# Weighted one-hots of a group of 16 edge tiles: 4 VectorE instructions on 8 tiles each in place of 16 on one tile

## The chip, the core and the metric

One core of a Trainium2 chip runs the whole program. The metric is device time in microseconds (us), the median of several runs. The engines are called as the profile calls them: PE is TensorE (PEld its weight loads), DVE is VectorE, ACT is ScalarE, POOL is GpSimd, SP is SyncE. A line such as L1215 is a line of the kernel before.

## The reference

A graph network on 12,500 nodes with 128 features and 212,500 edges, sorted by destination. Four residual layers follow each other; each normalises the nodes, gathers a row for every edge, and sums the rows per destination. Cut to what the kernel's gather passes compute:

```python
h = relu(layernorm(x))
# layer 0 (twice): mean over (destination, relation) of h[src], times w_rel, plus root
# layer 1: hr = h @ weight[r];  segment_sum(hr[rel_type, src] * norm, dst)
# layer 2 (twice): segment_sum(h[src], dst) / degree, times Wl, plus h @ Wr
# layer 3: segment_sum(h[src] * filter(edge_attr) * weight, dst), then two dense layers
x = x + layer(h)
```

So in every pass each destination receives a weighted sum of gathered rows: with 1/count of its relation, with the edge's own weight, or with 1/degree.

## The kernel before

The edges are cut into tiles of 128 and groups of 16 tiles (`GROUP`), 104 groups in all. The program alternates dense stages over the nodes, which write a table to DRAM, with passes over the edges. Pass 0 counts. **Passes 1 to 5 are the gather passes**: pass 1 (`LOOKUP`) and passes 2 to 5 (`PLAIN`). Pass 6 (`FILTER`) is built differently. In the profiled execution the first gathers of passes 1 to 5 start at 1135, 3906, 6578, 9199.5 and 11,723 us, and pass 5 ends by 14,250 us.

In a gather pass a group goes through five engines:

- **ACT** (`stage`, L692 to L700) copies the group's table rows, destinations and weights into small staging tiles, two banks by turns. It waits until PE is through with the group two before (`group_mm`).
- **POOL** (`gather`, L633) starts 16 indirect DMAs, one per tile, each fetching 128 rows of 512 bytes from the table into a bank of `rows` (the one bank is `rows`, the other lies in `scratch`). It waits for ACT's staging and for `group_mm` of the group two before, since that one's rows lie in the same bank.
- **DVE** (`gather_group` in the vector block) makes 16 one-hot matrices of 128x128, one per tile (`hot`: one bank in `tab_s`, the other in `scratch`). An element is the edge's weight where the edge's destination, counted from the start of a window, equals the column, and 0 elsewhere. The column numbers 0 to 127 (iota) lie in PSUM, `ps[7]`. In passes 2 to 5 the line is L1215: one `tensor_scalar` per tile does the compare and the multiply. The helper `one_hots` issues four of them and counts `hot_ready` up by one after the fourth, so that the sixteen come as four quads q = 0 to 3.
- **PE** (`gathered_products`, L840) multiplies, for each quad, four gathered tiles with their one-hots into a PSUM bank. It waits for `hot_ready` and for the quad's rows (`row_in`). After the last it counts `group_mm`.
- **DVE** adds the four windows to the accumulator (`add_group`, L1171), for the group before the current one, after the current one's one-hots.

Two passes do more on DVE. In pass 2 each group first runs 16 instructions with an accumulator (`weigh`, L1185) that find the degree weights. In pass 5 (`finds_dest`) each quad of one-hots is followed by four instructions with an accumulator (L1223) that compare the quad's sources pair by pair; two small ones at the group's end (L1237, L1240) write the result, and the next group's work waits for them (`dup_step`).

The order on each engine is that of the program; `walk` runs two groups in one loop iteration, one per bank.

Of the kernel before, what the change touches and what calls it, by code (L numbers as in the profile page):

```python
# [23 lines left out]
ALU = mybir.AluOpType  # L24
# [4 lines left out]
P = 128  # L29
GROUP = 16  # L30
QUAD = 4
SB = 4 * P
EPS = 1e-5
BANK = 512
# [29 lines left out]
def build(nc, d, out, n_nodes, n_edges):  # L64
# [41 lines left out]
    with ExitStack() as ctx:  # L106
# [3 lines left out]
        def sem(name):  # L110
            return ctx.enter_context(nc.semaphore(name))
# [140 lines left out]
        row_in = [[sem(f"row_in{b}{q}") for q in range(4)] for b in range(2)]  # L252
        rw_staged = sem("rw_staged")
        hot_ready = sem("hot_ready")
        mm_done = sem("mm_done")
        group_mm = sem("group_mm")
        type_ready = sem("type_ready")
# [766 lines left out]
        def _(dve):  # L1024
# [57 lines left out]
            reps = reps_of(dve)  # L1082
# [44 lines left out]
            def run_pass(pn):  # L1127
# [8 lines left out]
                with dve.Fori(0, reps) as r:  # L1136
                    set_windows(pn, r)
                    def one_hots(q, hot_of):

                        for j in range(QUAD):  # L1140
                            i = hot_of(QUAD * q + j)
                        i.then_inc(hot_ready, 1)
# [30 lines left out]
                    def gather_group(g, bank, i, first, last):  # L1173
# [36 lines left out]
                        for q in range(4):  # L1210
                            if kind == LOOKUP:
                                dve.wait_ge(look_mm, here * 2 + (q // 2 + 3))
                                weigh(q, lambda j: ps[2 + q][:, j * P:(j + 1) * P], lambda u: hot[:, u, :], hot_ready)
                            else:
                                one_hots(q, lambda u: dve.tensor_scalar(hot[:, u, :], ps[7][:, 0:P], rw[:, 0, u:u + 1],  # L1215
                                                                        rw[:, 1, u:u + 1], ALU.is_equal, ALU.mult))
                            if finds_dest:

                                dve.wait_ge(src_in[q], quads * 4 + 16)
                                dve.wait_ge(pair_step, quads + (q + 3))  # L1220
                                for j in range(QUAD):
                                    u = QUAD * q + j
                                    i = dve.scalar_tensor_tensor(  # L1223
                                        out=pairs[:, q % 2 * QUAD + j, :], in0=src_row[:, q, j * P:(j + 1) * P],
                                        scalar=src_st[:, bank, u:u + 1], in1=lower[:], op0=ALU.is_equal, op1=ALU.mult,
                                        accum_out=dup[:, 0, u:u + 1])
                                i.then_inc(pair_step, 1)
# [233 lines left out]
```

## Time and profile before

| | us |
|---|---|
| median of 3 runs | 18061.7 (18060.14 to 18072.1) |
| the profiled execution | 18053.9 |
| its span, first to last instruction | 18052.2 |
| POOL busy | 10775.8 (60%) |
| PE busy | 8070.6 (45%) |
| DVE busy | 6968.7 (39%) |
| L1215 in all, 6656 instructions | 1131.1 + 1117.1 |
| gathers L633 in all, 8320 | 3965.1 + 3966.0 |

The page says what share of the span each engine is busy; the timeline shows instructions in order of time, merged where alike, with the idle time before them and what ended it; the lines view groups instructions by line. "issue" is idle time in which an engine waits for nothing that the profile shows, and "remote" a releaser it cannot name. Equal waits of POOL for ACT or PE at the start of a group are called stops below.

### The profile page before, as it was taken

What the parts mean: (1) busy time and instruction counts of PE and PEld (TensorE: products, weight loads), DVE (VectorE), ACT (ScalarE), POOL (GpSimd) and SP (SyncE); (2) the same over time, 40 slices, a digit from 0 to 9 for tenths busy, and PEclk for the clock granted to TensorE, in tenths of its full rate; (3) what the DMA queues carried; (4) which work ended last, traced back from release to release, by engine and by line L of the source; (5) the groups of instructions that cost most, each with busy time, mean ns of one, the idle gap of its engine ahead of it and who ended that gap; (6) DMA issues with size and microseconds to landing.
All of it is one profiled execution on the core that took longest, in us unless ns stands there. A gap on an engine that the chain in (4) does not pass through costs nothing.

```text
span 18052.2 us, 179436 instructions
## 1 busy us (share of the span) xinstructions
PE 8070.6 (45%) x36107; PEld 6389.5 (35%) x36108; DVE 6968.7 (39%) x28429; ACT 3051.8 (17%) x6469; POOL 10775.8 (60%) x10307
## 2 busy tenths in 40 slices
PE   2463333362222243333343333433323477777777
PEld 1233333332222233333333333322222355555555
DVE  7632222234444442222232222244445434444443
ACT  0132222220000020000010000100000144444443
POOL 0046666636666636666546666566666358888882
PEclk6575555685555575555565555555555567777785
DMA  2143333341111131111121111233333256667665
GB/s 89 53 162 88 88 88 88 83 161 44 44 44 45 44 101 45 45 46 45 48 64 46 45 46 45 52 85 87 85 85 87 71 102 118 118 118 118 118 118 122
DMA packets 1043036, 1436.88 MB, mean 80 GB/s; under 512 B 208285, under 2 KB 644148, under 8 KB 1042956
## 3 DMA queue, kind: packets, MB, share of 16 engines
q0 software_dynamic: 552016, 851.84, 22.2%
q1 hardware_dynamic: 490984, 584.65, 11.5%
q8 instruction: 11, 0.18, 0.0%
q14 instruction: 25, 0.20, 0.0%
HBM read 1101.27 MB, written 334.40 MB: 80 GB/s over the span
## 4 chain that ended last, share of the span: by engine, by line
another core or an unknown queue 30%; DVE 23%; issue 20%; DMA 10%; PE 7%; POOL 6%; DVEq 2%; ACT 2%; ACTq 0%; POOLq 0%; SPq 0%
DMA agg_dram<-acc,sum_row 8%; POOL agg_dram L619 5%; DVE scratch L1215 5%; DVE tab_s L1215 5%; DVE xn_h L1223 3%; DVE xs L1185 3%; DVE acc L1171 2%; PE ps L1010 2%; PE ps L968 1%; DVE tab_s L1157 1%; DVE tab_s L1185 1%; DVE scratch L1185 1%; DMA table_dram<-tab_s 1%; DVEq L345 1%
## 5 line engine op out<-in xcount | busy, mean ns | idle before, releaser
L633 POOL DMA_INDIRECT scratch<-table_dram,row_st x4160 | 3965.1, 953 | 2208.4 <-issue 1274.8
L633 POOL DMA_INDIRECT rows<-table_dram,row_st x4160 | 3966.0, 953 | 2165.8 <-issue 1248.1
L840 PE MATMUL ps<-scratch 128*128 128x128 f32 x8320 | 2028.1, 415 | 3919.1 <-DMA scratch<-table_dram,row_st 1292.0
L840 PE MATMUL ps<-tab_s,rows 128*128 128x128 f32 x8320 | 1989.5, 410 | 3673.9 <-DMA rows<-table_dram,row_st 1429.8
L840 PEld LDWEIGHTS ps<-scratch 128*128 128x128 f32 x8320 | 1767.4, 310 | 4157.9 <-issue 2916.4
L840 PEld LDWEIGHTS ps<-tab_s,rows 128*128 128x128 f32 x8320 | 1740.7, 306 | 3904.2 <-issue 2810.5
L619 POOL DMA_INDIRECT agg_dram<-acc,sum_row x1664 | 2642.4, 1588 | 532.9 <-issue 387.0
L1171 DVE TENSOR_TENSOR acc<-ps,acc 128x128 f32 x2080 | 608.4, 292 | 4843.0 <-remote 4410.0
L692 ACT ACTIVATE row_st<-row_i 128x16 int32 (+1 forms) x520 | 111.4, 214 | 10015.5 <-remote 8169.5
L1215 DVE TENSOR_SCALAR scratch<-ps,rw_st 128x128 f32<-128x128 f32 x3328 | 1131.1, 403 | 454.7 <-issue 419.3
L1215 DVE TENSOR_SCALAR tab_s<-ps,rw_st 128x128 f32<-128x128 f32 x3328 | 1117.1, 402 | 261.1 <-issue 233.4
L826 PE MATMUL ps<-scratch,tab_s 128*128 128x128 f32 x3328 | 670.4, 365 | 838.4 <-DVE scratch L1308 806.4
L826 PEld LDWEIGHTS ps<-scratch,tab_s 128*128 128x128 f32 x3328 | 589.9, 266 | 896.3 <-issue 895.7
L599 POOL DMA_DIRECT2D table_dram<-tab_s x200 | 106.6, 533 | 1185.6 <-ACT tab_s L766 962.3
L1185 DVE SCALAR_TENSOR_TENSOR xs<-iota,rw_st,ps 128x128 f32<-128x128 f32 x1664 | 479.5, 344 | 608.6 <-remote 421.3
L1223 DVE SCALAR_TENSOR_TENSOR xn_h<-scratch,src_st,lower 128x128 f32<-128x128 int32 x1664 | 508.3, 347 | 362.5 <-issue 362.1
L1302 DVE COPY sum_row<-etype 128x4 int32 x416 | 83.1, 200 | 1461.5 <-POOLq L618 1408.9
L929 PE MATMUL ps<-scratch,acc 128*128 128x128 f32 x3328 | 590.7, 337 | 9.6 <-issue 5.1
L929 PEld LDWEIGHTS ps<-scratch,acc 128*128 128x128 f32 x3328 | 557.9, 253 | 16.5 <-issue 16.3
L881 PE MATMUL ps<-scratch,wfilt 20*128 20x512 f32 x836 | 546.6, 737 | 32.9 <-DMA scratch<-in_feat 25.7
L602 POOL DMA_DIRECT2D table_dram<-tab_s x100 | 75.5, 755 | 794.8 <-ACT tab_s L766 615.9
L889 PEld LDWEIGHTS ps<-wfilt,scratch 128*128 128x128 f32 x3336 | 505.4, 217 | 15.4
(193 smaller groups left out, 10976.7 us busy)
## 6 DMA issues: line engine op xcount, KB each, us to landing
scratch<-in_src_row SPq DMA_DIRECT2D x832, 256.0 KB
table_dram<-tab_s POOLq DMA_DIRECT2D x200, 640.0 KB, 3.2
scratch<-type_dram SPq DMA_DIRECT2D x416, 256.0 KB
scratch<-in_dst_row SPq DMA_DIRECT2D x416, 256.0 KB
rows<-table_dram,row_st POOLq DMA_INDIRECT x4160
scratch<-table_dram,row_st POOLq DMA_INDIRECT x4160
scratch<-table_dram SPq DMA_DIRECT2D x416, 64.0 KB
agg_dram<-acc,sum_row POOLq DMA_INDIRECT x1664
```

The costliest lines, as they stand in the source:

```text
L619: pool.indirect_dma_start(agg_dram[j], bass.IndirectOffsetOnAxis(ap=sum_row[:, QUAD * q + j:QUAD * q + j + 1], axis=0), sums[:, q, j * P:( ...
L633: pool.indirect_dma_start(row_banks[bank][:, u, :], None, table_dram[p["rels"]], bass.IndirectOffsetOnAxis(ap=row_st[:, bank, u:u + 1], ax ...
L826: mm = pe.matmul(o, lhs[:, u, :], rhs[:, u, :], start=j == 0 or not summed, stop=j == QUAD - 1 or not summed)
L840: mm = pe.matmul(ps[bank][:, q * P:(q + 1) * P], rows[:, u, :], hot[:, u, :], start=u % QUAD == 0, stop=u % QUAD == QUAD - 1)
L881: pe.matmul(ps[4][:], wfilt1[:], feat[:, q, :], start=True, stop=True).then_inc(f1_mm, 1)
L889: mm = pe.matmul(ps[6 + b][:, j * P:(j + 1) * P], f_buf[:, 2, b, j * P:(j + 1) * P], W["wfilt2"][:], start=False, stop=j == QUAD - 1)
L929: mm = pe.matmul(ps[5][:, j * P:(j + 1) * P], hotT[:, q % 2, j * P:(j + 1) * P], nodes[:, q % 2, :], start=True, stop=True)
L1010: pe.matmul(ps[3 + c % 4][:, 0:cut[1] - cut[0]], hT[:, j * P:(j + 1) * P], W[p["table"]][:, cut[0]:cut[1]], start=True, stop=True).then_in ...
L1171: dve.tensor_tensor(window, ps[bank][:, q * P:(q + 1) * P], window, ALU.add).then_inc(add_done, 1)
L1185: i = dve.scalar_tensor_tensor(out=out(u), in0=iota[:], scalar=rw[:, 0, u:u + 1], in1=looked_up(j), op0=ALU.is_equal, op1=ALU.mult, accum_ ...
L1215: one_hots(q, lambda u: dve.tensor_scalar(hot[:, u, :], ps[7][:, 0:P], rw[:, 0, u:u + 1], rw[:, 1, u:u + 1], ALU.is_equal, ALU.mult))
L1223: i = dve.scalar_tensor_tensor(out=pairs[:, q % 2 * QUAD + j, :], in0=src_row[:, q, j * P:(j + 1) * P], scalar=src_st[:, bank, u:u + 1], i ...
```

## The change

In passes 2 to 5, at the first quad of a group, DVE now issues four `tensor_tensor` instructions on 8 tiles (8 x 128 elements per partition): two compares of the iota, repeated over 8 tiles, with the destinations, repeated over 128 columns, and then two multiplies of `hot` in place with the weights, repeated over 128 columns. Each compare counts a new semaphore `hot_step`, and multiply k waits for compare k. Each multiply counts `hot_ready` up by two, so that PE learns of two quads at once. Quads 1 to 3 issue no one-hots. In pass 5 all one-hots of a group thus come ahead of its pair compares. Pass 1, pass 0, pass 6 and all other engines' code stay as they are.

```diff
+HALF = GROUP // 2
...
+        hot_step = sem("hot_step")
...
-                            else:
-                                one_hots(q, lambda u: dve.tensor_scalar(hot[:, u, :], ps[7][:, 0:P], rw[:, 0, u:u + 1],
-                                                                        rw[:, 1, u:u + 1], ALU.is_equal, ALU.mult))
+                            elif q == 0:
+                                halves = [slice(k * HALF, (k + 1) * HALF) for k in range(2)]
+                                for half_of in halves:
+                                    dve.tensor_tensor(hot[:, half_of, :],
+                                                      ps[7][:, 0:P].unsqueeze(1).broadcast_to([P, HALF, P]),
+                                                      rw[:, 0, half_of].unsqueeze(2).broadcast_to([P, HALF, P]), ALU.is_equal
+                                                      ).then_inc(hot_step, 1)
+                                for k, half_of in enumerate(halves):
+                                    dve.wait_ge(hot_step, dve.snap((reps * (pn - 2) + r) * ngroups + g) * 2 + (k + 1))
+                                    dve.tensor_tensor(hot[:, half_of, :], hot[:, half_of, :],
+                                                      rw[:, 1, half_of].unsqueeze(2).broadcast_to([P, HALF, P]), ALU.mult
+                                                      ).then_inc(hot_ready, 2)
```

## Rows read from the trace of the kernel before

**Rows 1.** The page, span and part 1: busy us (share), instructions of each engine.
```profile
span 18052.2 us, 179436 instructions
...
PE 8070.6 (45%) x36107; PEld 6389.5 (35%) x36108; DVE 6968.7 (39%) x28429; ACT 3051.8 (17%) x6469; POOL 10775.8 (60%) x10307
```
**Rows 2.** Gathers of passes 3 and 5, lines view: busy, mean ns, idle, releasers.
```profile
L633 POOL DMA_INDIRECT scratch<-table_dram,row_st x832 | 791.4, 951 | 412.2 <-issue 256.3 <-ACT row_st L692 80.5 <-PE ps L840 75.4
L633 POOL DMA_INDIRECT rows<-table_dram,row_st x832 | 791.3, 951 | 424.4 <-issue 251.5 <-PE ps L840 113.7 <-ACT row_st L692 59.2
...
L633 POOL DMA_INDIRECT rows<-table_dram,row_st x832 | 800.4, 962 | 466.5 <-issue 249.7 <-ACT row_st L692 216.8
L633 POOL DMA_INDIRECT scratch<-table_dram,row_st x832 | 799.6, 961 | 467.3 <-issue 250.5 <-ACT row_st L692 216.8
```
**Rows 3.** Timeline of pass 3, one stop: start, length, engine, line, idle before.
```profile
7131.28 2.05 PE L840 MATMUL ps<-scratch 128*128 128x128 f32 x8 [2.90 <-DMA scratch<-table_dram,row_st]
7148.76 0.95 POOL L633 DMA_INDIRECT rows<-table_dram,row_st  x1 [0.30 <-issue]
7154.92 0.22 ACT L692 ACTIVATE row_st<-row_i 128x16 int32 x1 [45.02 <-remote]
7155.97 0.95 POOL L633 DMA_INDIRECT scratch<-table_dram,row_st  x1 [6.25 <-PE ps L840]
```
**Rows 4.** Timeline of pass 3, one-hots and first products after that stop.
```profile
7156.94 5.19 DVE L1215 TENSOR_SCALAR scratch<-ps,rw_st 128x128 f32<-128x128 f32 x16 [0.43 <-issue]
7162.30 2.08 PE L840 MATMUL ps<-scratch 128*128 128x128 f32 x8 [6.78 <-DMA scratch<-table_dram,row_st]
```
**Rows 5.** Timeline of pass 5, one cycle of three groups, all engines.
```profile
12553.88 0.29 DVE L1171 TENSOR_TENSOR acc<-ps,acc 128x128 f32 x1 [2.73 <-issue]
12564.84 0.95 POOL L633 DMA_INDIRECT scratch<-table_dram,row_st  x1 [3.60 <-ACT row_st L692]
12573.46 1.37 DVE L1215 TENSOR_SCALAR scratch<-ps,rw_st 128x128 f32<-128x128 f32 x4 [0.78 <-issue]
12577.55 0.41 DVE L1215 TENSOR_SCALAR scratch<-ps,rw_st 128x128 f32<-128x128 f32 x1 [0.99 <-issue]
12583.89 0.95 POOL L633 DMA_INDIRECT scratch<-table_dram,row_st  x1 [0.30 <-issue]
12604.11 0.95 POOL L633 DMA_INDIRECT rows<-table_dram,row_st  x1 [0.30 <-issue]
12609.08 0.73 DVE L1215 TENSOR_SCALAR scratch<-ps,rw_st 128x128 f32<-128x128 f32 x2 [0.29 <-issue]
12609.88 2.08 PE L840 MATMUL ps<-scratch 128*128 128x128 f32 x8 [3.58 <-DVE scratch L1215]
12613.22 0.95 POOL L633 DMA_INDIRECT scratch<-table_dram,row_st  x1 [8.15 <-ACT row_st L692]
```
**Rows 6.** Timeline of pass 2, POOL: the longest stop of a cycle of four groups.
```profile
4775.16 0.95 POOL L633 DMA_INDIRECT scratch<-table_dram,row_st  x1 [6.53 <-ACT row_st L692]
```
**Rows 7.** Lines view by form: TENSOR_TENSOR of other sizes and places.
```profile
L1055 DVE TENSOR_TENSOR acc<-acc,etype 128x1280 f32<-128x1280 f32 x13 | 19.4, 1492 | 0.5
...
L1255 DVE TENSOR_TENSOR scratch<-scratch 128x512 f32<-128x512 f32 x418 | 287.5, 688 | 224.7 <-ACT scratch L661 161.2 <-issue 61.0 <-PE ps L889 1.0
...
L1367 DVE TENSOR_TENSOR xn_h<-ps,xs 128x512 f32<-128x512 f32 x100 | 69.2, 692 | 459.4 <-PE ps L968 452.0 <-DMA xs<-in_x 7.4
```
**Rows 8.** Windows of passes 3 and 5: us, busy us (count) of PE, PEld, DVE, ACT, POOL.
```profile
6578.00:8979.40 2401.40, 890.11 (x3320) 751.40 (x3320) 653.93 (x2071) 43.59 (x306) 1582.73 (x1664) 0.51 0.18 45
...
11722.90:14250.00 2527.10, 794.41 (x3304) 687.39 (x3304) 1226.95 (x5570) 89.67 (x514) 1599.99 (x1664) 0.54 0.33 86
```
**Rows 9.** Pair compares of pass 5 (lines); gathers' shortest, median and longest ns (source L633).
```profile
L1223 DVE SCALAR_TENSOR_TENSOR xn_h<-scratch,src_st,lower 128x128 f32<-128x128 int32 x1652 | 504.8, 347 | 362.5 <-issue 362.1
...
L633 POOL DMA_INDIRECT rows<-table_dram,row_st x4160: 946/952/1126, 1135.0 to 14219.7; - x199
```
**Rows 10.** Timeline of pass 4, POOL: two edges of a run of three groups.
```profile
9656.42 0.95 POOL L633 DMA_INDIRECT rows<-table_dram,row_st  x1 [0.30 <-issue]
...
9684.74 0.95 POOL L633 DMA_INDIRECT scratch<-table_dram,row_st  x1 [8.53 <-ACT row_st L692]
```

## Prediction, made before the changed kernel was run

> **What bounds the kernel now.** I read the page first, then the five gather passes one by one, then one cycle of a pass in the timeline. On the page POOL is the busiest engine with 60%, and DVE, the engine that the change relieves, stands at 39% [rows 1]: so the question is when POOL waits for DVE. In the gather passes POOL starts one gather every 0.95 + 0.30 us = 1.26 us [rows 3], so a group of 16 takes 20.1 us, and 104 groups 2092 us. Pass 3 takes 2401 us and pass 5 takes 2527 us [rows 8]. What is left over is stops: idle time of POOL put down to ACT or PE, 80.5 + 75.4 + 113.7 + 59.2 = 329 us in pass 3 and 2 x 216.8 = 434 us in pass 5 [rows 2]. Only these stops can shrink; the 2092 us per pass belong to POOL and the change leaves them alone.
>
> What makes a stop is seen in pass 3 [rows 3]. POOL runs two groups without a break and then stands for 6.25 us. It waits for the count `group_mm` of the group two before. PE began that group's last quad at 7131.28 and needs 2.05 us for it, yet ACT, which waits for the same count, moves only at 7154.92, some 21 us later and 6 us after POOL's last gather began. So the count arrives late, and it arrives when POOL has stopped. I can't say from the trace why; I take it as a fact of these passes: after two groups without a break POOL stands about 6.25 us. DVE has no part in it. Its sixteen one-hots begin 0.97 us after POOL and take 5.19 us, and PE's first quad waits for its rows, not for them [rows 4].
>
> Pass 5 shows a second fact [rows 5]. Its cycle is three groups: a stop of 3.60 us, two groups, a stop of 8.15 us, one group. The DVE begins the one-hots of the group in question at 12573.46, four of them in 1.37 us. From 12577.55 on single instructions come about 1.4 or 0.7 us apart, with the gap put down to "issue"; the last one-hots of the same group begin at 12609.08, over 35 us after the first, because twelve one-hots and the pair compares of three quads lie in between, each at that slow pace. PE's last quad begins at 12609.88, released by DVE, though the group's last gather was started at 12583.89. Here DVE does set the end of a stop: POOL's next gather is at 12613.22.
>
> **The change part by part.** First the instructions themselves. Sixteen `tensor_scalar` take 5.19 us together [rows 4]. A `tensor_tensor` on 1280 elements with a repeated operand takes 1492 ns, one on 512 elements 688 ns in SBUF and 692 ns with an operand in PSUM [rows 7]. The slope is (1492 - 688) / 768 = 1.047 ns per element, so 1024 elements cost 688 + 512 x 1.047 = 1224 ns, in PSUM or not, and four 4.9 us. DVE thus gains 0.3 us per group where it runs at full pace, none of it on a path that ends a stop in passes 3 and 4. Against this the Trainium skill (VectorE: DVE Perf Modes, "The TRN2 errata") prices a VectorE instruction at 58 cycles plus its elements from SBUF and 120 plus its elements from PSUM at 0.96 GHz. By that page, an estimate, sixteen old ones cost 4.13 us and the four new ones 4.64 us, so the change would lose half a microsecond of DVE per group. The row of 5.19 us decides for the old ones.
>
> The first quad is ready later: after three instructions (two compares, one multiply), 3 x 1.22 = 3.7 us, in place of 1.37 us. In pass 3 that is 7156.94 + 3.7 = 7160.6, and PE starts at 7162.30 for its rows' sake [rows 4]: 1.7 us of cover, cost nothing. If the cover were gone, the price would be at most 2.3 us per two groups. The added wait of each multiply for its compare costs little at full pace, since the second compare lies in between. In a slow stretch a wait of DVE for its own count can cost 2.73 us, as between two adds of the same group [rows 5]; behind it are queued the multiplies, and in pass 5 the pair compares, and only PE waits for them. Two such waits are 5.5 us, still far from 35 us, so I take nothing for them.
>
> **Pass 5.** 104 groups are about 35 cycles of three. Of 434 us of stops, 35 x 3.60 = 126 us are short ones, which leaves 308 / 35 = 8.8 us for a long one. With the change the group's one-hots are four instructions at the head: begun at 12573.46, done by 12578.4, at worst by 12584. PE then takes each quad as its rows land, shortly after 12583.89, and DVE is late no more. What is late next is the count itself, as in pass 3. I take 6.25 us for the long stop: its two groups run without a break, as those of pass 3 do, and DVE's pair compares remain. Gain 35 x (8.8 - 6.25) = 89 us. Bounds: nothing, and 35 x (8.8 - 3.6) = 182 us if the long stop falls to the short one's size.
>
> **Pass 2.** A cycle of four groups (26 in the pass) has one long stop of 6.53 us [rows 6]. To 6.25 it gains 26 x 0.28 = 7 us, which I take; the lower bound is 26 x (6.53 - 3.6) = 76 us.
>
> **Passes 3 and 4.** Nothing. Bound: if fewer DVE instructions let the count through sooner, POOL runs three groups and then stands for 8.53 us, as at one place of pass 4 [rows 10]; 8.53 / 3 = 2.84 us per group in place of 6.25 / 2 = 3.13, over 208 groups 59 us.
>
> **What it may cost POOL.** The two multiplies read both tensors from SBUF; the old instruction read one tensor from PSUM. The pair compares of pass 5 also read two tensors from SBUF, and there the gathers are longer: POOL is busy 1599.99 us against 1582.73 us in pass 3 [rows 8]. That is 17.3 us beside 1652 compares of 347 ns [rows 9], 573 us, or 3%. The new multiplies are 2 x 416 = 832 of 1.22 us, 1018 us in all; 3% is 31 us, and I take it. Upper bound: the longest gather is 1126 - 952 = 174 ns over the median, half of a compare's length [rows 9]; half of 1018 us is 509 us. Lower bound 0.
>
> The sum: -89 - 7 + 0 + 31 = -65 us, against the profiled execution's 18053.9 us (span 18052.2 plus 1.7 around it), which lies 7.8 us under the median of the runs. 17,989 there is **17,997 us** on the scale of the median.
>
> **The rivals.**
>
> A. The count itself comes sooner. In the slow stretch of pass 5 instructions seem to be let through one at a time, every 0.7 us; if PE's products and DVE's instructions share these turns, twelve fewer per group help all four passes. All lower bounds: 182 + 76 + 59 = 317 us, no cost at POOL: 17,745 us. For it: the pace is the same on both sides. Against it: in pass 3 DVE has run dry long before the stop, which comes all the same.
>
> B. The long stops of pass 5 don't shrink, because the pair compares, not the one-hots, keep DVE late: 32 instructions remain in a group at the slow pace, and the adds, the next group's staging and its one-hots stand behind them. Then only POOL's 31 us are left: 18,093 us, within 0.2%. That the four instructions come out slower than 1.22 us each, so that the change does not relieve DVE, ends here too.
>
> C. Slower: the multiplies hold POOL up. Place: every gather that is started while a multiply runs, in the busy runs of all four passes. Price: half of the multiplies' time, 509 us, less the 96 us gained: 18,475 us. It decides once more than 9% of their time lands on POOL (96 of 1018), three times what the compares of pass 5 show. A rule of the Trainium skill (SBUF — State Buffer, "Who interferes with whom") stands beside it: a VectorE instruction with two SBUF inputs shares a read interface with a GpSimd instruction that reads SBUF, and the later one waits for the whole of the earlier. A gather reads its offsets from SBUF, so by that rule a multiply could hold one back for its full length. The rows of the compares agree in kind (gathers lengthen beside them), at 3% of the time and not at all of it.
>
> **How the numbers follow.** This kernel's measurement tells about 0.2% (36 us) from no change: faster means under 18,026 us, slower over 18,098. The forecast (own range 17,900 to 18,025) has a chance of 0.46, A 0.16, B 0.23, C 0.15. Faster is forecast and A, 0.62; same is B, 0.23; slower is C, 0.15. The range runs from A's 17,745 to just above B's, 18,100, and leaves out C.
>
> **What would show it.** The 16 one-hots of a group become four instructions of about 1.2 us, 4.9 us together. In pass 5 PE's quads follow each other as rows land, the long stops are near 6.25 us, and POOL's idle for ACT and PE falls from 434 to about 345 us; passes 3 and 4 keep theirs. The gathers' mean stays within 20 ns of 951. A mean near 1000 would speak for C, 434 us unchanged for B, stops in passes 3 and 4 that come after three groups for A. The prediction is wrong if the four cost over 6 us, or if PE's first quad in pass 3 comes to wait for DVE.

## The result, and the profile after

The changed kernel takes **17,862.7 us** (median of 6 runs, 17,857.0 to 17,882.8) beside 18,060.9 us for the kernel before: a ratio of 0.989, 95% interval 0.9877 to 0.9902. The forecast of 17,997 us had the sign right and was short by nearly two thirds: -65 us were forecast on the scale of the profiled execution, and that execution became 178.3 us shorter (span 17,873.9 against 18,052.2). The time lies below the forecast's own range (17,900 to 18,025) and inside the whole range, which took in rival A.

The page after, span and part 1, and the costliest groups that answer to [rows 1, 2]. Lines are those of the changed kernel: L635 is L633 before, L694 is L692, L842 is L840; L1219 are the compares and L1225 the multiplies.

```profile
span 17873.9 us, 176108 instructions
...
PE 8191.0 (46%) x36107; PEld 6483.0 (36%) x36108; DVE 6665.8 (37%) x23437; ACT 3049.8 (17%) x6469; POOL 11006.6 (62%) x10307
...
L635 POOL DMA_INDIRECT rows<-table_dram,row_st x4160 | 4069.1, 978 | 2064.9 <-issue 1253.6
L635 POOL DMA_INDIRECT scratch<-table_dram,row_st x4160 | 4096.8, 985 | 1900.2 <-issue 1252.3
```

DVE lost 303 us of work and 4992 instructions. POOL, the busiest engine, got *busier* by 231 us, and the program is faster all the same. Both are seen pass by pass in the windows of passes 2 to 5 after (columns as in [rows 8]: stretch, us, busy us and count of PE, PEld, DVE, ACT, POOL, then clock, DMA share, GB/s; from the first gather to 1 us after the last):

```profile
3905.90:6332.30 2426.40, 783.35 (x3704) 701.55 (x3704) 1105.45 (x4243) 43.59 (x306) 1658.30 (x1664) 0.57 0.18 45
6561.30:8946.90 2385.60, 884.41 (x3320) 756.04 (x3320) 598.07 (x828) 43.56 (x306) 1625.85 (x1664) 0.51 0.18 46
9167.40:11551.70 2384.30, 880.30 (x3320) 755.74 (x3320) 598.00 (x828) 43.57 (x306) 1626.12 (x1664) 0.51 0.18 46
11673.30:14082.30 2409.00, 854.68 (x3320) 738.89 (x3320) 1133.42 (x4358) 89.45 (x514) 1672.62 (x1664) 0.51 0.34 90
```

The same windows of passes 2 and 4 of the kernel before (3 and 5 are [rows 8]):

```profile
3906.00:6356.10 2450.10, 709.66 (x3708) 662.82 (x3709) 1198.12 (x5499) 43.57 (x306) 1582.75 (x1664) 0.59 0.18 45
9199.50:11598.90 2399.40, 886.74 (x3320) 752.23 (x3320) 653.99 (x2071) 43.57 (x306) 1582.67 (x1664) 0.50 0.18 45
```

So pass 2 lost 23.7 us, pass 3 15.8, pass 4 15.1 and pass 5 118.1, together 172.7. POOL's busy time in the four rose by 75.6 + 43.1 + 43.5 + 72.6 = 234.8 us. What fell is the stops. After the change, lines view, gathers of pass 3 and then of pass 5:

```profile
L635 POOL DMA_INDIRECT scratch<-table_dram,row_st x832 | 823.0, 989 | 384.4 <-issue 249.7 <-ACT row_st L694 134.7
L635 POOL DMA_INDIRECT rows<-table_dram,row_st x832 | 802.9, 965 | 393.3 <-issue 250.8 <-ACT row_st L694 142.5
...
L635 POOL DMA_INDIRECT rows<-table_dram,row_st x832 | 842.2, 1012 | 367.0 <-issue 256.6 <-ACT row_st L694 84.1 <-PE ps L842 26.3
L635 POOL DMA_INDIRECT scratch<-table_dram,row_st x832 | 830.4, 998 | 376.0 <-issue 250.9 <-ACT row_st L694 66.0 <-PE ps L842 59.1
```

Idle for ACT or PE is 277 us in pass 3 (329 before) and 236 us in pass 5 (434 before). The waits of PE that the trace puts down to the one-hots are 6.0 us in all of pass 3; in pass 5 they fall from 437 us (163 waits) to 157 us (21 waits).

One start of a group in pass 5 shows both sides (timeline, columns as in [rows 3]):

```profile
12417.46 0.95 POOL L635 DMA_INDIRECT rows<-table_dram,row_st  x1 [5.99 <-ACT row_st L694]
...
12418.85 2.35 DVE L1219 TENSOR_TENSOR tab_s<-ps,rw_st 128x1024 f32<-128x1024 f32 x2 [0.35 <-DVE etype L1251]
...
12421.12 2.35 DVE L1225 TENSOR_TENSOR tab_s<-tab_s,rw_st 128x1024 f32<-128x1024 f32 x2
12421.22 1.94 POOL L635 DMA_INDIRECT rows<-table_dram,row_st  x1 [0.30 <-issue]
...
12424.82 2.08 PE L842 MATMUL ps<-tab_s,rows 128*128 128x128 f32 x8 [5.98 <-DMA rows<-table_dram,row_st]
```

All one-hots are made in 2 x 2.35 us (one row holds both compares, the next both multiplies); PE's first quad waits for rows, not for them; the stop ahead of the group is 5.99 us, near the 6.25 us that was forecast; and the gather begun beside the multiplies takes 1.94 us in place of 0.95.

Where a stop comes from is seen in pass 3 after the change (timeline of PE):

```profile
7568.56 2.05 PE L842 MATMUL ps<-scratch 128*128 128x128 f32 x8 [3.70 <-DMA scratch<-table_dram,row_st]
7573.44 1.44 PE L842 MATMUL ps<-tab_s,rows 128*128 128x128 f32 x5 [2.83 <-DMA rows<-table_dram,row_st]
7575.79 0.37 PE L842 MATMUL ps<-tab_s,rows 128*128 128x128 f32 x1 [0.91 <-issue]
...
7580.69 0.37 PE L842 MATMUL ps<-tab_s,rows 128*128 128x128 f32 x1 [1.74 <-issue]
7582.79 0.37 PE L842 MATMUL ps<-tab_s,rows 128*128 128x128 f32 x1 [1.73 <-issue]
7585.59 0.37 PE L842 MATMUL ps<-tab_s,rows 128*128 128x128 f32 x1 [2.43 <-issue]
7588.39 0.37 PE L842 MATMUL ps<-tab_s,rows 128*128 128x128 f32 x1 [2.43 <-issue]
7590.49 0.37 PE L842 MATMUL ps<-tab_s,rows 128*128 128x128 f32 x1 [1.73 <-issue]
7591.20 1.27 PE L842 MATMUL ps<-tab_s,rows 128*128 128x128 f32 x2 [0.34 <-issue]
7593.29 3.76 PE L842 MATMUL ps<-tab_s,rows 128*128 128x128 f32 x18 [0.82 <-issue]
```

and of POOL around it:

```profile
7585.97 0.95 POOL L635 DMA_INDIRECT rows<-table_dram,row_st  x1 [0.30 <-issue]
7594.66 0.95 POOL L635 DMA_INDIRECT scratch<-table_dram,row_st  x1 [7.74 <-ACT row_st L694]
```

The group whose count POOL needs had its last quad at 7568.56. From 7575.79 on PE's matmuls of the next group come singly, 2.1 or 2.8 us apart, all but one of them waiting for nothing that the profile shows. Only when POOL has stood for some us does PE run freely (7593.29), and then the old count arrives too. The same is there in pass 3 before, at this stop later and shorter: POOL's last gather is that of 7148.76 [rows 3], and its stop ends at 7155.97:

```profile
7151.47 0.77 PE L840 MATMUL ps<-tab_s,rows 128*128 128x128 f32 x2 [3.04 <-DMA rows<-table_dram,row_st]
7152.62 0.37 PE L840 MATMUL ps<-tab_s,rows 128*128 128x128 f32 x1 [0.39 <-issue]
7153.33 0.37 PE L840 MATMUL ps<-tab_s,rows 128*128 128x128 f32 x1 [0.33 <-issue]
7154.03 0.37 PE L840 MATMUL ps<-tab_s,rows 128*128 128x128 f32 x1 [0.33 <-issue]
7154.73 0.80 PE L840 MATMUL ps<-tab_s,rows 128*128 128x128 f32 x3 [0.33 <-issue]
```

The distances are 0.70 us and whole multiples of it, as on DVE in [rows 5]. Before the change POOL mostly ran two groups between such stretches in passes 3 and 4, now three: 34 stops in each pass, where the spacing of the gathers shows 49 and 47 before.

### The profile page after: what moved, and what is told of

It is laid out like the page before. It is cut to its first block and busy times, and to the rows that moved or that the text cites. A ratio compares the mean times of both kernels' runs of the same rounds, so it can differ in the third digit from the quotient of the medians.

```text
span 17873.9 us, 176108 instructions
## 1 busy us (share of the span) xinstructions
PE 8191.0 (46%) x36107; PEld 6483.0 (36%) x36108; DVE 6665.8 (37%) x23437; ACT 3049.8 (17%) x6469; POOL 11006.6 (62%) x10307
## 5 line engine op out<-in xcount | busy, mean ns | idle before, releaser
L635 POOL DMA_INDIRECT rows<-table_dram,row_st x4160 | 4069.1, 978 | 2064.9 <-issue 1253.6
L635 POOL DMA_INDIRECT scratch<-table_dram,row_st x4160 | 4096.8, 985 | 1900.2 <-issue 1252.3
L842 PE MATMUL ps<-scratch 128*128 128x128 f32 x8320 | 2044.0, 415 | 3620.1 <-DMA scratch<-table_dram,row_st 1781.6
L842 PE MATMUL ps<-tab_s,rows 128*128 128x128 f32 x8320 | 2064.8, 416 | 3536.3 <-DMA rows<-table_dram,row_st 1947.2
L842 PEld LDWEIGHTS ps<-scratch 128*128 128x128 f32 x8320 | 1790.0, 312 | 3870.1 <-issue 3192.6
L842 PEld LDWEIGHTS ps<-tab_s,rows 128*128 128x128 f32 x8320 | 1799.3, 312 | 3782.4 <-issue 3111.8
L694 ACT ACTIVATE row_st<-row_i 128x16 int32 (+1 forms) x520 | 111.5, 214 | 9805.9 <-remote 7949.7
L1225 DVE TENSOR_TENSOR scratch<-scratch,rw_st 128x1024 f32<-128x1024 f32 x416 | 490.5, 1217 | 139.2 <-remote 127.4
L1219 DVE TENSOR_TENSOR scratch<-ps,rw_st 128x1024 f32<-128x1024 f32 x416 | 491.7, 1221 | 99.6 <-issue 79.7
```

Source lines behind the costliest of these rows:

```text
L635: pool.indirect_dma_start(row_banks[bank][:, u, :], None, table_dram[p["rels"]], bass.IndirectOffsetOnAxis(ap=row_st[:, bank, u:u + 1], ax ...
L842: mm = pe.matmul(ps[bank][:, q * P:(q + 1) * P], rows[:, u, :], hot[:, u, :], start=u % QUAD == 0, stop=u % QUAD == QUAD - 1)
L1219: dve.tensor_tensor(hot[:, half_of, :], ps[7][:, 0:P].unsqueeze(1).broadcast_to([P, HALF, P]), rw[:, 0, half_of].unsqueeze(2).broadcast_to ...
L1225: dve.tensor_tensor(hot[:, half_of, :], hot[:, half_of, :], rw[:, 1, half_of].unsqueeze(2).broadcast_to([P, HALF, P]), ALU.mult).then_inc( ...
```

## The experiments

Each time is a median, and each ratio is to the kernel before on the same chip. The us of passes 1 to 5 are windows of one profiled execution per run. How far such windows differ without cause is seen where the code is the same: pass 1, which nothing changes before e11, is between 2461.8 and 2475.6 us, and passes 3 and 4 of the changed kernel, e8 and e12 between 2384.3 and 2387.1 us. On the chip of e9 to e11 these passes are longer (pass 1 by some 38 us, passes 3 and 4 by some 10), so their windows are compared with each other.

| run | us | ratio (95%) | pass 1 | 2 | 3 | 4 | 5 |
|---|---|---|---|---|---|---|---|
| before, profiled | 18,053.9 | | 2468.8 | 2450.1 | 2401.4 | 2399.4 | 2527.1 |
| changed | 17,862.7 | 0.989 (0.9877 to 0.9902) | 2467.3 | 2426.4 | 2385.6 | 2384.3 | 2409.0 |
| e1 weights in PSUM | 17,878.4 | 0.990 (0.9883 to 0.9916) | 2464.5 | 2431.4 | 2382.6 | 2383.2 | 2419.7 |
| e2 no multiply | 17,846.5 | 0.9883 (0.9866 to 0.9899) | 2465.9 | 2408.1 | 2382.6 | 2381.6 | 2407.5 |
| e3 twelve memsets | 17,943.8 | 0.9934 (0.9917 to 0.995) | 2461.8 | 2449.3 | 2388.5 | 2391.7 | 2444.5 |
| e4 order alone | 17,997.0 | 0.9966 (0.9953 to 0.9978) | 2468.6 | 2452.4 | 2401.5 | 2397.4 | 2465.8 |
| e5 32 on ACT | 17,925.7 | 0.9927 (0.9911 to 0.9944) | 2470.2 | 2440.5 | 2388.5 | 2398.4 | 2421.0 |
| e6 half of PE | 17,855.9 | 0.9892 (0.9876 to 0.9909) | 2468.8 | 2443.3 | 2345.8 | 2336.8 | 2434.5 |
| e7 iota in SBUF | 17,994.8 | 0.9967 (0.9955 to 0.998) | 2475.6 | 2418.0 | 2439.9 | 2441.7 | 2423.1 |
| e8 batched 2 and 5 | 17,862.3 | 0.9894 (0.9878 to 0.9911) | 2464.1 | 2403.1 | 2386.7 | 2387.1 | 2417.7 |
| e9 one piece (other chip) | 18,040.7 | 0.9934 (0.9917 to 0.9951) | 2505.5 | 2429.5 | 2439.3 | 2441.7 | 2430.2 |
| e10 four pieces (other chip) | 17,993.9 | 0.9907 (0.989 to 0.9923) | 2505.7 | 2444.0 | 2390.8 | 2395.9 | 2455.7 |
| e11 batched 1 and 2 (other chip) | 17,918.4 | 0.9861 (0.9844 to 0.9877) | 2509.8 | 2415.0 | 2396.1 | 2394.4 | 2418.7 |
| e12 batched 1, 2 and 5 | 17,860.4 | 0.9887 (0.9871 to 0.9904) | 2481.2 | 2402.8 | 2386.4 | 2384.9 | 2407.8 |

On the chip of e9 to e11 the kernel before took 18,169.6 us.

**e1 and e2: do the holds cost time?** A hold is what a gather lasts over its usual 0.95 us. e1 copies the weights to PSUM, so that the multiplies have only one SBUF operand:

```diff
+        wt_ps = ps[7][:, P + 4 * GROUP:P + 6 * GROUP].rearrange("p (b u) -> p b u", b=2)
...
+                                dve.tensor_copy(wt_ps[:, bank, :], rw[:, 1, :]).then_inc(hot_step, 1)
...
-                                                      rw[:, 1, half_of].unsqueeze(2).broadcast_to([P, HALF, P]), ALU.mult
+                                                      wt_ps[:, bank, half_of].unsqueeze(2).broadcast_to([P, HALF, P]), ALU.mult
```

> The weights of a group are first copied by DVE into free columns of ps[7] (one more small instruction per group), so that a multiply reads hot from SBUF and the weights from PSUM; all else as in the changed kernel. Theory H (a multiply with two SBUF inputs holds a gather up): gathers beside the multiplies fall back to 952 ns, POOL's busy time of passes 2 to 5 falls by about 235 us, the stops stay, and the time is about 17,640 us. Rival L (any long VectorE instruction holds a gather up, wherever its operands lie): gathers as in the changed kernel, 17,860 us. Rival G (the holds only fill time that POOL would else have stood in stops): gathers fall back to 952 ns, but the stops grow by as much, 17,820 to 17,870 us.

e2 leaves the multiplies out and lets the compares count `hot_ready`:

```diff
-                                                      ).then_inc(hot_step, 1)
-                                for k, half_of in enumerate(halves):
-                                    dve.wait_ge(hot_step, dve.snap((reps * (pn - 2) + r) * ngroups + g) * 2 + (k + 1))
-                                    dve.tensor_tensor(hot[:, half_of, :], hot[:, half_of, :],
-                                                      rw[:, 1, half_of].unsqueeze(2).broadcast_to([P, HALF, P]), ALU.mult
                                                       ).then_inc(hot_ready, 2)
```

> The two multiplies are left out (the sums are then without weights): two VectorE instructions per group of one-hots. H: as with the weights in PSUM, gathers at 952 ns and about 17,640 us; since the one-hots are also ready 2.4 us sooner, up to 50 us less if PE's first quad still waits for them. L: half of the long instructions are gone, so half of the 235 us, 17,745 us. G: 17,820 to 17,870 us.

e1, gathers' shortest, median and longest ns (source view), then windows of its passes 3 and 5:

```profile
L636 POOL DMA_INDIRECT rows<-table_dram,row_st x4160: 946/952/1083, 1136.0 to 14058.3; - x199
...
6554.30:8936.90 2382.60, 873.01 (x3320) 747.02 (x3320) 603.87 (x931) 43.58 (x306) 1582.49 (x1664) 0.51 0.18 46
...
11664.30:14084.00 2419.70, 747.01 (x3320) 677.97 (x3320) 1134.84 (x4460) 89.49 (x514) 1598.82 (x1664) 0.55 0.33 90
```

The holds are gone: the longest gather is 1083 ns, and POOL's busy time of the four passes falls by 236 us against the changed kernel. Compares and multiplies are as long as ever (1214 and 1211 ns), so L falls: it is the second SBUF operand. And the time is the same: the four passes are 11.6 us longer in all, not 235 shorter, as POOL's idle for ACT or PE in them grows by 231 us (1052.9 to 1284.2). H falls as a price, and G holds. e2 agrees: no multiply, no hold, 16 us less. Passes 3 and 4 take 2382 to 2386 us in all three kernels, whatever POOL's busy time, and whatever the runs: the changed kernel and e2 have 34 stops in pass 3, e1 has 56, after one, two or three groups.

**e3, e4: number or order?** e3 adds twelve memsets of one PSUM column to each group:

```diff
+                                for t in range(12):
+                                    dve.memset(ps[7][:, P + 8 * GROUP + t:P + 8 * GROUP + t + 1], 0.0)
```

> Twelve memsets of one PSUM column follow the four instructions, so that a group has 16 VectorE instructions as before the change, at nearly the changed kernel's VectorE time. Theory N (the number of VectorE instructions sets how late group_mm comes): in passes 3 and 4 POOL stops again after two groups, about 6.25 us, pass 5 gives back most of its 186 us less of stops, and with the holds kept the time is 18,100 to 18,290 us. Rival T (the number as such does nothing, the stops go by what DVE and PE have to do): stops after three groups as in the changed kernel, 17,860 us, at most 30 us more.

e3 came between N and T, 81 us over the changed kernel. Pass 2 is back at its time of before and pass 5 gives back 35.5 of 118 us, as N says; but pass 3 keeps its runs of three groups and gives back 2.9 us, pass 4 7.4. In passes 3 and 4 the number of VectorE instructions is thus not what brought the gain (15.8 and 15.1 us), or not alone.

e4 puts all one-hots of the kernel before at the first quad:

```diff
-                            else:
-                                one_hots(q, lambda u: dve.tensor_scalar(hot[:, u, :], ps[7][:, 0:P], rw[:, 0, u:u + 1],
-                                                                        rw[:, 1, u:u + 1], ALU.is_equal, ALU.mult))
+                            elif q == 0:
+                                for k in range(4):
+                                    one_hots(k, lambda u: dve.tensor_scalar(hot[:, u, :], ps[7][:, 0:P], rw[:, 0, u:u + 1],
+                                                                            rw[:, 1, u:u + 1], ALU.is_equal, ALU.mult))
```

> The kernel before with one edit: all 16 one-hots of a group are issued at the first quad, still 16 instructions. In passes 2 to 4 nothing moves; in pass 5 the one-hots come ahead of all pair compares. Theory N (the number sets the stops): pass 5 stays within 20 us of 2527 us, 18,040 to 18,080 us in all. Rival O (in pass 5 the order does it): stops of pass 5 fall as in the changed kernel, by 150 to 200 us, 17,860 to 17,910 us. My own working on pass 5 rested on order and number together.

Window of pass 5 in e4, for [rows 8]:

```profile
11729.70:14195.50 2465.80, 675.47 (x3296) 632.03 (x3296) 1207.57 (x5552) 89.67 (x514) 1605.35 (x1664) 0.58 0.33 88
```

Order alone takes 61.3 us off pass 5 and nothing off the others: half of that pass's 118.1. Of the other 57 us the memsets of e3, in the new order, give back 35.5, so most of it goes with the number. N said that order does nothing and O that it does all; it has half.

**e5, e6: whose instructions are held back?** e5 adds 32 ACTIVATEs of one column to each group, on ACT:

```diff
+                        if pn > 1:
+                            act.wait_ge(tiny_done, act.snap(reps * ((pn - 2) * ngroups) + here) + 1)
+                            for t in range(32):
+                                i = act.activation(tiny[:, t:t + 1], ones[:, 0:1], ACT.Copy)
+                            i.then_inc(tiny_done, 1)
```

> The changed kernel, and ACT, which is idle for most of these passes, runs 32 ACTIVATEs of one column per group of passes 2 to 5 after its staging; nothing waits for them. Theory P (the instructions of all engines go through at one shared pace, so one on an idle engine costs too): the twelve memsets on DVE cost 23 us in pass 2, 36 in pass 5 and 3 to 7 in passes 3 and 4, so 32 on ACT cost some 60 in pass 2, 95 in pass 5 and 10 to 20 each in passes 3 and 4: 18,030 to 18,070 us. Rival D (only the instructions that DVE itself has to get through matter): 17,865 us, within 30.

The timeline of ACT in pass 3 of e5:

```profile
7506.78 0.20 ACT L709 ACTIVATE tiny<-ones 128x1 f32<-128x1 f32 x1 [1.19 <-issue]
7507.49 0.20 ACT L709 ACTIVATE tiny<-ones 128x1 f32<-128x1 f32 x1 [0.50 <-issue]
7508.20 0.20 ACT L709 ACTIVATE tiny<-ones 128x1 f32<-128x1 f32 x1 [0.51 <-issue]
7537.87 0.21 ACT L697 ACTIVATE row_st<-row_i 128x16 int32 x1 [29.47 <-remote]
```

Here ACT is through 29 us before it is needed, so its own staging isn't late; yet the four passes grow by 43.1 us, and the ratio's interval lies above the changed kernel's. Instructions on an idle engine do cost time, in kind as P says, but 43.1 / (32 x 416) = 3.2 ns each against 68.7 / (12 x 416) = 13.8 ns for a memset on DVE: a quarter of the 175 us or more that P expected, and over D's limit. The ACTIVATEs shown come 0.71 us apart, a step that PE and DVE have too in their slow stretches.

e6 leaves out every second of PE's products:

```diff
-                    for u in range(QUAD * q, QUAD * (q + 1)):
+                    for u in range(QUAD * q, QUAD * (q + 1), 2 if pn > 1 else 1):
...
-                                       start=u % QUAD == 0, stop=u % QUAD == QUAD - 1)
+                                       start=u % QUAD == 0, stop=u % QUAD == QUAD - (2 if pn > 1 else 1))
```

> The changed kernel with half of the gathered tiles' products left out in passes 2 to 5 (tiles 0 and 2 of each quad are multiplied, 1 and 3 are not, so the sums are partial): half of PE's matmuls and weight loads in these passes. Theory P: some 32 to 37 records of 127 per group go, in passes 3 and 4 as well; these fall from 2384 us towards POOL's own 104 x 20.5 = 2130 us, by 100 to 250 us each, the time is 17,000 to 17,550 us. Rival R (the 2381 us of passes 3 and 4, reached with 2, 4 and 5 one-hot instructions alike, is set by the gathered rows' transfers, 1 MB per group): passes 3 and 4 stay at about 2381 us, passes 2 and 5 fall to that at most, 17,790 to 17,860 us.

The time as a whole would pass for R; the passes do not. Passes 3 and 4 fall by 39.8 and 47.5 us, below the 2382 us at which the others end, with all rows still transferred: R's floor is not one of the transfers alone. POOL now mostly runs four groups, but then stands for over 8 us, so P's 100 to 250 us don't come. Passes 2 and 5 get longer, by 16.9 and 25.5 us. In pass 5 the slow steps have moved to DVE, and PE waits for its one-hots (timeline of e6, DVE and then PE):

```profile
12322.24 0.35 DVE L1234 SCALAR_TENSOR_TENSOR xn_h<-scratch,src_st,lower 128x128 f32<-128x128 int32 x1 [2.00 <-issue]
12324.35 0.35 DVE L1234 SCALAR_TENSOR_TENSOR xn_h<-scratch,src_st,lower 128x128 f32<-128x128 int32 x1 [1.29 <-issue]
...
12348.33 3.78 PE L842 MATMUL ps<-tab_s,rows 128*128 128x128 f32 x16 [32.43 <-DVE tab_s L1225]
```

**e7, e9, e10: how long a hold, and when is it paid?** e7 gives the compares a second SBUF operand too:

```diff
-                                                      ps[7][:, 0:P].unsqueeze(1).broadcast_to([P, HALF, P]),
+                                                      iota[:].unsqueeze(1).broadcast_to([P, HALF, P]),
```

> The changed kernel with one edit: the compares read the column numbers from iota in SBUF and not from ps[7], so that they too have two SBUF inputs. Gathers are then held up beside the compares as well, about 235 us more of POOL's busy time. Theory G (a hold costs nothing while POOL has stops to give up): stops fall by about as much, 17,860 to 17,910 us. Rival H (a hold costs its length): 18,100 us.

The time lies between G and H. POOL's busy time of the four passes rises by 374 us more, of which some 20 are no holds (all gathers are 3 ns longer in this execution, in pass 1 too, 5 us a pass). Pass 2 pays nothing, pass 5 14 us of 103; passes 3 and 4 pay 54.3 of 104.1 and 57.4 of 103.1. Windows of pass 3, e7 and then e9 and e10:

```profile
6551.80:8991.70 2439.90, 878.21 (x3320) 748.97 (x3320) 598.41 (x828) 43.58 (x306) 1729.96 (x1664) 0.50 0.18 45
```
```profile
6594.50:9033.80 2439.30, 879.78 (x3320) 748.97 (x3320) 593.75 (x620) 43.59 (x306) 1728.77 (x1664) 0.50 0.18 45
```
```profile
6605.60:8996.40 2390.80, 873.89 (x3320) 748.17 (x3320) 628.26 (x1244) 43.57 (x306) 1603.36 (x1664) 0.51 0.18 46
```

So G holds only to a depth: in passes 3 and 4 the first 43 us of holds were free, and of the next 104 about half was paid. The stops of pass 3 show where it ends. e2, the changed kernel and e7 have 34 each, and POOL's idle for ACT or PE is 318, 277 and 227 us (e7's gathers, lines view):

```profile
L635 POOL DMA_INDIRECT rows<-table_dram,row_st x832 | 868.6, 1044 | 371.4 <-issue 250.8 <-PE ps L842 90.7 <-ACT row_st L694 29.8
L635 POOL DMA_INDIRECT scratch<-table_dram,row_st x832 | 861.4, 1035 | 356.6 <-issue 249.7 <-ACT row_st L694 100.7 <-PE ps L842 6.1
```

In the timelines the mean stop is 8.8, 7.6 and 6.1 us (6.1 in e9 too). Of the first 43 us of holds 41 came off the stops; of the next 104 only 50 did. That fits a least stop of about 6.1 us, near the 6.25 us of [rows 3]: holds are free until the stops are down to it.

e9 (`HALF = GROUP`, one compare and one multiply) and e10 (`HALF = GROUP // 4`, four of each) change the size:

> The changed kernel with one compare and one multiply of 16 tiles per group in place of two and two of 8. Theory N (the number of VectorE instructions): two fewer per group, at the 5.75 us per instruction and group of the twelve memsets (69 us over four passes), 12 us less: about 17,850 us. Rival Q (my cover of 1.7 us ahead of PE's first quad is used up): all sixteen one-hots are ready 4.9 us after DVE begins, 1.2 us later than now, PE's quads come later after every stop, up to 160 stops x 1.2 us = 190 us: 17,900 to 18,050 us. The multiplies' length as a whole is the same, so theory H by itself moves nothing.

> The changed kernel with four compares and four multiplies of 4 tiles per group. Theory N: four instructions more per group, 23 us: about 17,885 us. A compare or multiply of 512 elements takes 0.69 us, so eight take 5.5 us against 4.9; the first quad's multiply would be done 3.45 us after DVE begins, like now, so Q moves nothing.

Lengths of the multiplies and of the gathers (source view: shortest, median, longest ns), e9 and then e10:

```profile
L1225 DVE TENSOR_TENSOR tab_s<-tab_s,rw_st x208: 2291/2293/2367, 3950.7 to 14202.4; 128x2048 f32<-128x2048 f32 x104
...
L635 POOL DMA_INDIRECT rows<-table_dram,row_st x4160: 949/955/3071, 1135.8 to 14230.3; - x199
```
```profile
L1225 DVE TENSOR_TENSOR tab_s<-tab_s,rw_st x832: 677/684/767, 3947.4 to 14169.4; 128x512 f32<-128x512 f32 x167
...
L635 POOL DMA_INDIRECT scratch<-table_dram,row_st x4160: 949/955/1488, 1154.1 to 14194.6; - x199
```

and of the changed kernel:

```profile
L1225 DVE TENSOR_TENSOR tab_s<-tab_s,rw_st x416: 1209/1216/1278, 3913.0 to 14044.6; 128x1024 f32<-128x1024 f32 x139
...
L635 POOL DMA_INDIRECT rows<-table_dram,row_st x4160: 946/952/2007, 1135.5 to 14060.1; - x199
```

The longest hold is 3071 - 955 = 2116 ns, 2007 - 952 = 1055 and 1488 - 955 = 533 ns, each 150 to 180 ns short of one multiply. What a multiply adds to POOL in pass 3 is measured against pass 1 of the same execution, which has as many gathers and no such multiplies (1588.3 us in e9, 1587.5 in e10, 1582.9 in the changed kernel): one of 16 tiles (1728.77 - 1588.3) / 104 = 1.35 us, one of 8 tiles 42.9 / 208 = 0.21, one of 4 tiles 15.8 / 416 = 0.04. e9 has the fewest instructions and is slower than the changed kernel: N fails at this size, the longer holds decide (passes 3 and 4 are 43 and 47 us longer than e11's on the same chip, which makes the one-hots as the changed kernel does). Whether Q adds to it was not separated; e7 has as long a pass 3 with as much of POOL's time and no later one-hots, which leaves little to Q there. e10's ratio is what N had (17,885 of 18,061 is 0.9903), with shorter holds and more instructions, though the changed kernel's 0.989 lies in its interval too: against e11 passes 3 and 4 are alike (-5.3 and +1.5 us) and pass 5 is 37 us longer. Two pieces of 8 tiles lie between the two costs.

**e8, e11, e12: does it carry to other lines?** e8 batches the pair compares of pass 5 and the degree weights of pass 2; in pass 5

```diff
-                                for j in range(QUAD):
-                                    u = QUAD * q + j
-                                    i = dve.scalar_tensor_tensor(
...
+                                if q % 2:
...
+                                    dve.tensor_tensor(pairs[:], src_row[:, q - 1:q + 1, :].rearrange("p q (j e) -> p (q j) e", e=P),
+                                                      src_st[:, bank, part].unsqueeze(2).broadcast_to([P, HALF, P]),
+                                                      ALU.is_equal).then_inc(pair_step, 2)
...
+                                    dve.tensor_tensor(pairs[:], pairs[:], lower[:].unsqueeze(1).broadcast_to([P, HALF, P]),
+                                                      ALU.mult).then_inc(pair_done, 1)
...
+                                    dve.tensor_reduce(dup[:, 0, part], pairs[:], AX.X, ALU.add).then_inc(pair_done, 1)
```

> The changed kernel with the same kind of change on two other lines: in pass 5 the 16 pair compares with accumulator of a group (32 records) become 2 compares, 2 multiplies and 2 reductions of 8 tiles; in pass 2 the 16 degree weights with accumulator (32 records) become 4 multiplies of the 0/1 one-hots with the looked-up degrees and 4 reductions of 4 tiles. Passes 3 and 4 as they are. Theory P or D (fewer VectorE instructions, shorter passes): at 1.9 us per instruction and pass in pass 2 and 3 in pass 5, down to the 2381 us of passes 3 and 4 at least: 2425 and 2408 us fall by 20 to 45 and 27 to 75 us, 17,745 to 17,820 us. Rival H (the four more long instructions with two SBUF inputs per group of pass 5 hold POOL up, and these cost): pass 5 some 50 us longer, 17,880 us or more.

Pass 2 falls by 23.3 us, as P or D had it; pass 5 rises by 8.7 us, with 98.6 us more of POOL's busy time: neither gained nor paid in full. The median is unchanged.

e11 keeps pass 2's part and batches pass 1, where the multiply's second operand lies in PSUM:

```diff
+                                dve.tensor_tensor(hot[:, part, :], hot[:, part, :],
+                                                  ps[2 + q][:, :].rearrange("p (j e) -> p j e", e=P), ALU.mult
+                                                  ).then_inc(hot_ready, 1)
```

> The changed kernel with the looked-up weights batched as well. Pass 1: the 16 one-hots with accumulator of a group (32 records) become 2 compares of 8 tiles, 4 multiplies of 4 tiles by the looked-up values in PSUM and 2 reductions of 8 tiles. Pass 2: as in the batched kernel before. No new instruction has two large SBUF inputs. Theory N or P: pass 2 falls by 23 us as it did there; in pass 1, at 1.9 us per record (pass 2's price), 24 fewer give 46 us: 17,790 us. Rival S (pass 1's stops go by its 48 matmuls, 27 ACT and 22 SP records per group and not by DVE): pass 1 stays at 2466 us, 17,840 us.

e12 adds pass 5's batch with `lower` and the sources copied to PSUM (`lower_ps`, `src_ps`):

> The version with passes 1 and 2 batched, and pass 5's pair compares batched too, this time with lower and the sources copied into free columns of ps[7], so that the compares and the multiplies by lower have one SBUF input each (one more small copy per group). Theory G with N: pass 5 has 21 records fewer per group and no new holds; it falls below the 2417 us that it had with the same compares and their holds, to between the 2381 us of passes 3 and 4 and 2406 us: a ratio to the kernel before of 0.984 to 0.9855. Rival W (the chain of compare, multiply and reduction, each waiting for the one before, takes as long as the records saved): pass 5 at 2408 us or more, a ratio of 0.986 to 0.987.

Windows of pass 1 in e11 and in e12:

```profile
1136.00:3645.80 2509.80, 931.82 (x4946) 788.62 (x4947) 859.83 (x1343) 622.01 (x1030) 1587.95 (x1664) 0.58 0.33 86
```
```profile
1135.10:3616.30 2481.20, 953.33 (x4949) 796.51 (x4949) 859.72 (x1343) 622.99 (x1030) 1582.86 (x1664) 0.57 0.34 87
```

DVE goes from 3842 instructions to 1343 in pass 1, and the pass is no shorter: 4 us longer than e9's and e10's on that chip, 14 us longer than the changed kernel's in e12. By its time e11 lies between N or P (0.985) and S (0.9878); pass 1 itself, in both runs, is no shorter, as S has it. In e12 pass 5 is at 2407.8 us, 9.9 us less than with e8's holds, but only 1.2 us less than in the changed kernel, though DVE has 2594 instructions fewer there (4358 against 1764). That is at the edge of W, and the ratio is above both W's and G's. e11 has the lowest ratio of all, but its interval only touches that of the changed kernel, on another chip, and e12 with the same passes 1 and 2 is level with it. No version here is shown to beat the changed kernel.

## Why the prediction was right in sign, and where it failed

- **DVE's cost, four at 1.22 us.** Right: 1221 ns for the compares and 1217 to 1220 ns for the multiplies, in PSUM or not, 4.9 us a group. By the Trainium skill (VectorE: DVE Perf Modes, "The TRN2 errata") the four were an estimate of 4.64 us, more than its 4.13 us for the sixteen; the rows say 4.88 against 5.19, so the measurement decides for a gain.
- **Cover of PE's first quad.** Held at 8 tiles: in the start shown of pass 5 PE waits for rows, the one-hots being done 1.35 us before, and in pass 3 PE's first quad begins 2.4 us or more after the first multiply has ended.
- **Pass 5, -89.** Right in kind, too small in size: -118.1 us, with the holds in it. DVE sets the end of few stops (PE waits 157 us for one-hots, 437 before), the count is what is late next, and the stop shown is 5.99 us. The term took the short stops and the groups between them as given; but POOL now stops after two or three groups, 42 times in place of 66, and the idle fell by 198 us, more than the term's upper bound of 182. Half of the gain is the order (e4).
- **Passes 3 and 4, nothing.** This step failed. "DVE has no part in it" is refuted: the passes are 15.8 and 15.1 us shorter with a change of DVE's instructions alone. The stops fell by 52 and 51 us there, and POOL runs three groups in place of two, as the bound and rival A had it. But 43 us of that are holds in the place of stops, and the longer runs are not the gain: e1 has the same time with 56 stops. The stretch in which the count is late is one in which PE's own matmuls come singly. What in the change brought the 15 us stays open: order did nothing (e4), twelve more instructions gave back 2.9 and 7.4 us (e3), and e10, with four counts of `hot_ready` a group as before the change, keeps these passes at e11's.
- **Pass 2, -7.** Too small: -23.7, and e3's twelve instructions take all of it back. PE still waits 846 us for one-hots there, behind the degree weights (1008 before).
- **POOL's holds, +31.** This step failed twice. Its size: 24% of the multiplies' time (234.8 of 981.5 us), not 3%; the row of the pair compares, 347 ns long, could not be carried to 1.2 us by their share, since the mean hold grows faster than the length (e9, e10). The rule of the Trainium skill (SBUF — State Buffer, "Who interferes with whom"), by which the later of the two waits for the whole of the earlier, fits the longest gathers of all three sizes to within 150 to 180 ns, and e1, where one SBUF operand ends it. And its price: the sum added holds to stops as if each were on the path. POOL waits less for a count that comes when it comes, so the first holds were free (e1: 236 us of holds removed, no gain). With the measured 235 us the sum as written would have given a kernel 139 us slower (-89 - 7 + 235); that the sign held in spite of this step is luck.
- **The sum.** All misses lie on one side: 29 us of the missing 113 are pass 5, 31 passes 3 and 4, 17 pass 2, 31 the holds that were charged, and 6 lie outside these passes.
- **The rivals.** A's sign (stops after three groups) and C's (gathers' mean 981 ns over the five passes, 953 before; 1005 in pass 5) both came, and C's point of 9% was passed by far without deciding. They were treated as exclusive; they happened together.
- **B** did not come: the pair compares remained, and pass 5's idle fell all the same.

What lies behind the 0.70-us steps stays open. They are seen on whichever engine has many small instructions (PE in passes 3 and 4, DVE in pass 5 before and in e6, ACT in e5), more instructions on an idle engine cost time (e5), and the steps ease when POOL stands. Late fetching of instructions is an unlikely reason: the DMA queues of instructions moved 35 packets in the whole execution of the changed kernel. The Trainium skill (NOTIFIC — the notification-queue block, "7.1 Overflow: three behaviours, one of which stalls the engine") says that the block that takes the engines' records holds its producers back rather than lose a record inside. That would fit; no run here shows it, and a run without records wasn't tried.

## What to carry to other kernels

A stop that ends by a count is not a cost of its own: before adding a new delay on the waiting engine to the sum, ask whether the count would have come any sooner, and take the larger of the two. It holds only as far as the stops can shrink (to some 6.1 us here, e7). A VectorE instruction on many tiles with both operands in SBUF holds back a gather that GpSimd starts beside it for nearly its own length; keep such instructions short or put one operand in PSUM, and measure the hold at the size that is meant. Fewer instructions pay only in passes whose slow stretch they put off (2 and 5 here, not 1, and not a second time in 5, e12), so try them pass by pass.

## What was not expected of the hardware

- In the stretch shown of pass 3, after three groups of gathers without a break, PE's matmuls fall from a quad in 2.05 us to one per 2.1 or 2.8 us with nothing waited for, and a count from before that stretch is seen only after it.
- Taking 236 us of work off the busiest engine changed nothing (e1), while 32 column-wide ACTIVATEs on an idle engine cost 43 us over four passes (e5).
- The multiply of a group's 2048 elements per partition adds 1.35 us to POOL in one piece, 0.41 in two and 0.15 in four (pass 3).
- Half of PE's work left out made passes 2 and 5 longer, by 17 and 26 us (e6).
